# Top-1 expert layer: down products that keep the activations stationary, with the output bias as a row on every partition

## What was changed

The down product is made with the ReLU outputs as the stationary operand and the weights as the moving one, so that its result has tokens on partitions: two groups of 128 tokens, four products of 128 columns each, in place of four products of 256 columns. The second turning (turn_y) is gone, and so are the column tile y and the copy on ScalarE. The bias becomes a row of 128 values on every partition, loaded beside the down weights of each expert and copied with them (640 columns per block in place of 512); VectorE adds it and writes the output rows itself. Each of the two banks of yr_ps now holds the result of every second block. GpSimd's weight copy waits for the addition (r_copied) where it waited for the product (y_ready).

```diff
@@ -1746,6 +1746,17 @@
 WIDE = P + 4
 
 
+def expert_weights(nc, g, a):
+
+    made = Weights(nc, g, "f1_mlp", [("w1", [P, 32, P], a["f1_w1"]), ("b1", [P, 32], a["f1_b1"])])
+    down = g.area[:, made.end:made.end + 8 * (CH + P)].rearrange("p (e q) -> p e q", e=8)
+    made.tiles["w2"] = g.area[:, made.end:made.end + 8 * (CH + P)]
+    made.moves.append((down[:, :, 0:CH], a["f1_w2"].rearrange("p (e t) q -> p e (t q)", e=8)))
+    made.moves.append((down[:, :, CH:CH + P], a["f1_b2"].unsqueeze(0).to_broadcast([P, 8, P])))
+    made.all = 64
+    return made
+
+
 class Routed:
 
 
@@ -1755,7 +1766,7 @@
         self.rows, self.slot = make("rows", [P, NT, WIDE]), make("slot", [P, NT], mybir.dt.int32)
         self.expert = make("expert", [P, BLOCKS], mybir.dt.int32)
         self.ends, self.block_k = make("ends", [P, 8]), make("block_k", [P, BLOCKS])
-        self.b1, self.b2 = make("b1c", [P, BLOCKS, 4]), make("b2c", [P, BLOCKS])
+        self.b1 = make("b1c", [P, BLOCKS, 4])
         self.sent = nc.dram_tensor("f1_sent", [SLOTS, WIDE], F32, kind="Internal").ap()
         self.back = nc.dram_tensor("f1_back", [TOK + SLOTS, P], F32, kind="Internal").ap()
 
@@ -1960,24 +1971,23 @@
     per, wide = 4, BLOCK // P
     groups = [range(i, min(i + 3, BLOCKS)) for i in range(0, BLOCKS, 3)]
     with Stage(nc, name) as s:
-        w1, w2 = (w.tiles[x].rearrange("p t q -> p (t q)") for x in ("w1", "w2"))
+        w1, w2 = w.tiles["w1"].rearrange("p t q -> p (t q)"), w.tiles["w2"]
         xs, to = s.sb("xs", [P, SLOTS // P, WIDE]), s.sb("to", [P, SLOTS // P], mybir.dt.int32)
         xt, h = s.sb("xt", [P, 2, BLOCK]), s.sb("h", [P, 2, per, BLOCK])
-        y, yr = s.sb("y", [P, 2, BLOCK]), s.sb("yr", [P, 3, wide, P])
+        yr = s.sb("yr", [P, 3, wide, P])
         got = s.sb("got", [P, NT, P])
         own, expert = s.sb("own", [P, BLOCKS, 8]), s.sb("number", [P, BLOCKS])
-        b1m, b2m = s.sb("b1m", [P, BLOCKS, 4, 8]), s.sb("b2m", [P, BLOCKS, 8])
+        b1m = s.sb("b1m", [P, BLOCKS, 4, 8])
         step, blocks_ready = s.sem("step"), s.sem("blocks_ready")
-        wu, wd = s.sb("wu", [P, 4, CH]), s.sb("wd", [P, 4, CH])
+        wu, wd = s.sb("wu", [P, 4, CH]), s.sb("wd", [P, 4, CH + P])
         w_copied = s.sem("w_copied")
         xp, yr_ps = s.ps("xp", [P, 2, CH]), s.ps("yr_ps", [P, 2, CH])
-        yp, rp = yr_ps[:, 0, 0:BLOCK], yr_ps[:, 1, 0:BLOCK]
+        yp = lambda i, j: yr_ps[:, i % 2, j * P:(j + 1) * P]
         zp = s.ps("zp", [P, 4, CH])
         kept = lambda x: g.ctx.enter_context(nc.semaphore(f"{name}_{x}"))
         scattered, x_here = kept("scattered"), [s.sem(f"x_here{i}") for i in range(len(groups))]
         x_turned, x_copied = s.sem("x_turned"), s.sem("x_copied")
-        z_ready, relu_done, y_ready, y_copied = (s.sem(x) for x in ("z_ready", "relu_done", "y_ready", "y_copied"))
-        r_turned, r_copied = s.sem("r_turned"), s.sem("r_copied")
+        z_ready, relu_done, y_ready, r_copied = (s.sem(x) for x in ("z_ready", "relu_done", "y_ready", "r_copied"))
         to_ready, r_sent = s.sem("to_ready"), [kept(f"r_sent{u}") for u in range(3)]
         got_here = [s.sem(f"got_here{c}") for c in range(NCH)]
         o_turned, o_added = s.sem("o_turned"), s.sem("o_added")
@@ -1997,11 +2007,11 @@
                 pool.wait_ge(blocks_ready, 1)
 
                 def take_weights(i):
-                    first = pool.value_load(routed.expert[0:1, i:i + 1], min_val=0, max_val=7) * CH
+                    expert = pool.value_load(routed.expert[0:1, i:i + 1], min_val=0, max_val=7)
                     if i >= 4:
-                        pool.wait_ge(y_ready, i - 3)
-                    pool.tensor_copy(wu[:, i % 4, :], w1[:, bass.ds(first, CH)]).then_inc(w_copied, 1)
-                    pool.tensor_copy(wd[:, i % 4, :], w2[:, bass.ds(first, CH)]).then_inc(w_copied, 1)
+                        pool.wait_ge(r_copied, i - 3)
+                    pool.tensor_copy(wu[:, i % 4, :], w1[:, bass.ds(expert * CH, CH)]).then_inc(w_copied, 1)
+                    pool.tensor_copy(wd[:, i % 4, :], w2[:, bass.ds(expert * (CH + P), CH + P)]).then_inc(w_copied, 1)
 
                 for i in range(4):
                     take_weights(i)
@@ -2050,32 +2060,24 @@
 
                 def down(i):
                     pe.wait_ge(w_copied, 2 * i + 2)
-                    if i >= 1:
-                        pe.wait_ge(y_copied, i)
-                    for t in range(per):
-                        pe.wait_ge(relu_done, per * i + t + 1)
-                        mm = pe.matmul(yp, wd[:, i % 4, t * P:(t + 1) * P], h[:, i % 2, t, :],
-                                       start=t == 0, stop=t == per - 1)
+                    if i >= 2:
+                        pe.wait_ge(r_copied, i - 1)
+                    for j in range(wide):
+                        for t in range(per):
+                            if j == 0:
+                                pe.wait_ge(relu_done, per * i + t + 1)
+                            mm = pe.matmul(yp(i, j), h[:, i % 2, t, j * P:(j + 1) * P], wd[:, i % 4, t * P:(t + 1) * P],
+                                           start=t == 0, stop=t == per - 1)
                     mm.then_inc(y_ready, 1)
 
-                def turn_y(i):
-                    pe.wait_ge(y_copied, i + 1)
-                    if i >= 1:
-                        pe.wait_ge(r_copied, i)
-                    for j in range(wide):
-                        mm = pe.transpose(rp[:, j * P:(j + 1) * P], y[:, i % 2, j * P:(j + 1) * P], g.ident[:, :])
-                    mm.then_inc(r_turned, 1)
-
                 turn_x(0)
-                for i in range(BLOCKS + 2):
+                for i in range(BLOCKS + 1):
                     if i + 1 < BLOCKS:
                         turn_x(i + 1)
                     if i < BLOCKS:
                         up(i)
-                    if 1 <= i <= BLOCKS:
+                    if i >= 1:
                         down(i - 1)
-                    if i >= 2:
-                        turn_y(i - 2)
                 for c in range(NCH):
                     pe.wait_ge(got_here[c], 16)
                     if c >= 4:
@@ -2091,12 +2093,6 @@
 
             @block.scalar
             def _(act):
-                def rows(i):
-                    act.wait_ge(r_turned, i + 1)
-                    if i >= 3:
-                        act.wait_ge(r_sent[i % 3], 32 * (i // 3))
-                    act.copy(yr[:, i % 3, :, :], rp.rearrange("p (j d) -> p j d", d=P)).then_inc(r_copied, 1)
-
                 act.wait_ge(blocks_ready, 1)
                 for i in range(BLOCKS):
                     for t in range(per):
@@ -2105,10 +2101,6 @@
                             act.wait_ge(y_ready, i - 1)
                         act.activation(h[:, i % 2, t, :], zp[:, 2 * (i % 2) + t // 2, at(t)], ACT.Relu,
                                        bias=routed.b1[:, i, t:t + 1]).then_inc(relu_done, 1)
-                    if i >= 2:
-                        rows(i - 2)
-                for i in range(BLOCKS - 2, BLOCKS):
-                    rows(i)
                 norm.scalar(act)
 
             @block.vector
@@ -2133,10 +2125,7 @@
                 link(dve.tensor_tensor(b1m[:, :, :, :], own[:, :, :].unsqueeze(2).to_broadcast([P, BLOCKS, 4, e]),
                                        w.tiles["b1"].rearrange("p (e t) -> p t e", t=4).unsqueeze(1).to_broadcast(
                                            [P, BLOCKS, 4, e]), ALU.mult))
-                link(dve.tensor_reduce(routed.b1[:, :, :], b1m[:, :, :, :], AX.X, ALU.add))
-                link(dve.tensor_tensor(b2m[:, :, :], own[:, :, :],
-                                       w.tiles["b2"].unsqueeze(1).to_broadcast([P, BLOCKS, e]), ALU.mult))
-                dve.tensor_reduce(routed.b2[:, :], b2m[:, :, :], AX.X, ALU.add).then_inc(blocks_ready, 1)
+                dve.tensor_reduce(routed.b1[:, :, :], b1m[:, :, :, :], AX.X, ALU.add).then_inc(blocks_ready, 1)
                 dve.wait_ge(blocks_ready, 1)
 
                 def take_x(i):
@@ -2147,10 +2136,11 @@
 
                 def take_y(i):
                     dve.wait_ge(y_ready, i + 1)
-                    if i >= 2:
-                        dve.wait_ge(r_turned, i - 1)
-                    dve.tensor_scalar(y[:, i % 2, :], yp, routed.b2[:, i:i + 1], None,
-                                      ALU.add).then_inc(y_copied, 1)
+                    if i >= 3:
+                        dve.wait_ge(r_sent[i % 3], 32 * (i // 3))
+                    dve.tensor_tensor(yr[:, i % 3, :, :], yr_ps[:, i % 2, 0:BLOCK].rearrange("p (j d) -> p j d", d=P),
+                                      wd[:, i % 4, CH:CH + P].unsqueeze(1).to_broadcast([P, wide, P]),
+                                      ALU.add).then_inc(r_copied, 1)
 
                 def take_numbers(k):
                     dve.wait_ge(x_here[k], 16)
@@ -3075,10 +3065,7 @@
             qkv1 = weights("a1", "qkv", glu0.end, *((k, square) for k in ("wq", "wk", "wv")))
```

(5 more changed lines are left out.)

## What the kernel has to compute

```python
    def _L1_ffn_ref(x, router_w, W1, b1, W2, b2):
        ...
        final_e = _route(tokens, router_w)
        out = jnp.zeros_like(tokens)
        for e in range(E):
            h = jax.nn.relu(tokens @ W1[e] + b1[e])
            y = h @ W2[e] + b2[e]
            out = out + jnp.where((final_e == e)[:, None], y, 0.0)
        return out.reshape(Lx, Bx, D)
```

## The kernel as it stood

| | before |
|---|---|
| median of 3 executions | 2955.64 us |
| the profiled execution: its own time | 2958.96 us |
| the profiled execution: its span | 2957.1 us |
| granted TensorE clock, mean of the span | 0.928 |
| TensorE busy (matmul) | 2594.8 us, 88% |
| VectorE busy | 2195.1 us, 74% |
| ScalarE busy | 1969.4 us, 67% |
| GpSimd busy | 1432.4 us, 48% |

### Its profile

How to read it: one execution, slowest core, us unless ns; L and a number is a source line. 1 busy time by engine, 2 the same in 40 slices (tenths; PEclk the granted TensorE clock), 3 DMA queues, 4 the chain that set the end, 5 groups by cost and what they waited for, 6 DMA issues and landing times. The chain is left out here.

```text
span 2957.1 us, 45488 instructions
## 1 busy us (share of the span) xinstructions
PE 2594.8 (88%) x16456; PEld 1075.4 (36%) x16456; DVE 2195.1 (74%) x2684; ACT 1969.4 (67%) x3755; POOL 1432.4 (48%) x1994
## 2 busy tenths in 40 slices
PE   7899999999767789999999925876999999998887
PEld 3122222222257412222222214723555553443333
DVE  7999999996345499999999561266999995556467
ACT  4699999997233369999999702475777773227344
POOL 4666666651566366666665116514888881000000
PEclk9799999999978879999999957986999999999799
DMA  4211111113333411111111222112555550430000
GB/s 132 56 35 37 39 39 39 36 30 79 42 97 96 118 46 26 25 26 28 28 28 25 94 50 80 58 65 71 185 192 175 188 185 21 112 99 22 1 0 29
DMA packets 190220, 202.05 MB, mean 68 GB/s; under 512 B 69814, under 2 KB 143926, under 8 KB 189726
## 3 DMA queue, kind: packets, MB, share of 16 engines
q1 hardware_dynamic: 153518, 160.34, 18.4%
q0 software_dynamic: 36320, 38.76, 4.7%
q10 hardware_dynamic: 160, 0.07, 0.0%
HBM read 148.18 MB, written 46.45 MB: 66 GB/s over the span
## 5 line engine op out<-in xcount | busy, mean ns | idle before, releaser
L936 DVE TENSOR_REDUCE a_mx<-a_att_s 128x2 f32<-128x1024 f32 x930 | 1084.7, 1218 | 72.2 <-PE a_att_s L804 70.3
L915 ACT ACTIVATE a_att_pt<-a_att_st 128x512 f32<-128x512 f32 x2048 | 1085.3, 604 | 72.9 <-PE a_att_st L833 57.6
L833 PE MATMUL a_att_st<-a_qst,a_kst 50*128 50x512 bf16 x2048 | 649.9, 385 | 4.2 <-ACT a_att_pt L915 1.6
L820 PE MATMUL a_att_av<-a_att_pt,a_att_vst 128*32 128x256 f32 (+1 forms) x7168 | 628.5, 422 | 8.4
L804 PE MATMUL a_att_s<-a_kst,a_qst 48*128 48x512 bf16 x1984 | 563.9, 389 | 15.4 <-DVE a_mx L936 9.3
L833 PEld LDWEIGHTS a_att_st<-a_qst,a_kst 50*128 50x128 bf16 x2048 | 151.9, 94 | 544.0 <-ACT a_att_pt L915 453.3
L2648 POOL TENSOR_TENSOR g_xn<-m2s_hs,m2s_cb 128x1024 f32<-128x1024 f32 x128 | 298.8, 2359 | 70.7 <-DVE m2s_hs L2612 70.7
L2612 DVE TENSOR_TENSOR_SCAN m2s_hs<-m2s_da,m2s_bps 128x1024 f32<-128x1024 f32 x128 | 287.2, 2279 | 12.1 <-PE m2s_bps L2515 9.9
L820 PEld LDWEIGHTS a_att_av<-a_att_pt,a_att_vst 128*32 128x32 f32 x7168 | 143.1, 108 | 328.7 <-ACT a_att_pt L915 199.5
L2488 PE MATMUL m2s_yps<-g_xn,g_ident 128*128 128x512 f32 x512 | 241.7, 595 | 4.7 <-POOL g_xn L2648 4.7
L678 POOL TENSOR_TENSOR g_area<-g_area 128x512 f32<-128x512 f32 x248 | 172.4, 695 | 142.5 <-ACT g_area L906 127.9
(11 more groups left out here) (620 smaller groups left out, 3937.4 us busy)
## 6 DMA issues: line engine op xcount, KB each, us to landing
m2s_cb<-m_bc SPq DMA_DIRECT2D x128, 512.0 KB, 3.9
f_share<-f_comb_rows SPq DMA_DIRECT2D x128, 128.0 KB, 3.0
f_xs<-f_sent SPq DMA_DIRECT2D x20, 396.0 KB, 5.1
a_qst<-a_qstk POOLq DMA_DIRECT2D x122, 64.0 KB, 2.3
a_kst<-a_kstk POOLq DMA_DIRECT2D x122, 64.0 KB, 2.4
a_qstk<-a_qkv_part SPq DMA_DIRECT2D x16, 384.0 KB, 3.2
f_sent<-g_area SPq DMA_DIRECT2D x26, 198.0 KB, 2.5
a_kstk<-a_qkv_part SPq DMA_DIRECT2D x32, 128.0 KB
```

Of the source, the lines that this page charges most:

```text
L820: mm = pe.matmul(av[32 * gr:32 * gr + 32, at], vst[u][:, kt, h, :], pt[:, 4 * (kt % 4) + 2 * half + h, at], start=kt == 0, stop=kt == 7)
L833: pe.matmul(st[:, e % 3, :], kst[u][64 * h:64 * h + STACK, kt * P:(kt + 1) * P], qst[u][64 * h:64 * h + STACK, half * CH:(half + 1) * CH], ...
L915: act.activation(pt[:, e % 16, :], st[:, e % 3, :], ACT.Exp, scale=scale).then_inc(exp_done, 1)
L936: dve.tensor_reduce(mx[:, par, 2 * cut:2 * cut + 2], s1[:, cut % 2, :, :], AX.X, ALU.max).then_inc(s1_used, 1)
```

## A guess before measuring

TensorE was taken to bound the expert stage, GpSimd close behind. Turnings (4.6 us), the bank wait (0.4 us) and a shorter drain gave 7.4 us less, 6.6 if GpSimd bounds; forecast 2948.4 us, range 2945.5 to 2952.5.

## Timing with the edit

Change in run time: -0.21%.

| | before | after |
|---|---|---|
| median | 2957.71 us (17 runs, 2953.68 to 2961.2) | 2951.37 us (17 runs, 2950.27 to 2954.91) |
| ratio after / before, 95% interval | | 0.9979 [0.9972, 0.9987] |
| profiled execution: its own time | 2958.96 us | 2950.33 us |
| profiled execution: span | 2957.1 us | 2948.7 us |
| granted TensorE clock | 0.928 | 0.928 |

What follows compares the result with a forecast made beforehand.

Steps and rivals of the forecast that it cites:

- most likely case: Whole kernel: faster by over 0.2%, under 2949.7 us, chance 0.70; within 0.2% had 0.23, slower 0.07.
- TensorE bounds the blocks: Expert stage: TensorE's products follow one another without a gap, so it sets the 3.89 us of one block.
- The removed turning is 0.22 us a block: Each block of the expert stage: dropping turn_y takes 0.22 us off TensorE's 3.89 us.
- The down product stays as long: Each block: sixteen instructions of 128 columns take 1.76 us, eight of 256 took 1.72 us; a block takes 3.67 to 3.7 us.
- GpSimd is the next bound: Each block: GpSimd's 3.58 us grow by 0.1 to 0.2 us to 3.7 to 3.8 us, still under 3.89.
- The wait for the PSUM bank of the block before: At the last down product: it no longer waits for that bank, some 0.4 us.
- The last addition starts 5.1 us earlier: End of the stage: the last addition would start at about 1894.4 us in place of 1899.5 us.
- the scatters of block 21 start right after its addition: Drain: they start near 1893.4 us; the last scatter begins at about 1897.2 to 1898 us, where it began at 1904.6.
- The strongest way to a slower kernel: Down product: weight loads of 0.14 us that don't hide make it 2.24 us, a block 4.2 us, the kernel about 2960 us.

## Afterwards

### Why the prediction came out nearly right

The main cause of the measured gain is that the second turning no longer stands in TensorE's queue. The expert stage is 5.9 us shorter, measured from the first bias addition to the last row scatter: 89.02 us before, 83.12 us after. With the old down product kept and only the turning left out it took 82.93 us, and the kernel 2951.24 us. The gain has two parts: the 23 blocks follow each other faster, since TensorE has less to do in each (3.15 us), and the drain, the end of the stage in which the last rows leave, is shorter (2.75 us). The medians of the whole kernel differ by 6.3 us (2957.71 to 2951.37 us, ratio 0.9979, 0.9972 to 0.9987). The prediction said 7.2 us less than the 2955.64 us of its three runs, 2948.4 us, with a range (2945.5 to 2952.5 us) that holds the measured time. Of the 3.0 us between 2948.4 and 2951.37 us, 2.1 us are no step of the prediction: the kernel before has its median at 2957.71 us over 17 runs. Its most likely case, faster by over 0.2%, is met by the ratio only barely (0.21%, interval 0.13 to 0.28%), and its bound of 2949.7 us by the absolute time not at all.

- TensorE bounds the blocks. Right. With two spare turnings a block put back on TensorE, whose result nobody reads, a block went from 3.73 to 3.95 us and the stage grew by 4.36 us, 20 times 0.22 us; the kernel took 2954.99 us.
- The removed turning is 0.22 us a block. Right: in the changed kernel the turning of x and the up product follow the down product at once.
- The down product stays as long, so a block takes 3.67 to 3.7 us. This step failed by a small amount, and it is the largest miss of the sum. Sixteen instructions of 128 columns took 1.78 us where eight of 256 took 1.72 us. A block took 3.73 us. The old down product with the turning left out took 3.68 us a block. The prediction had 1.76 us for the sixteen in one sentence, and then took the whole 21 x 0.22 = 4.6 us as gain and subtracted nothing. From the addition of block 0 to that of block 21 there are 20 turnings less, 4.4 us, and 21 down products longer by 0.06 us, 1.2 us; the measured net gain was 3.15 us (81.30 to 78.15 us).
- Per instruction that is 1.78 / 16 = 0.111 us for 128 columns and 1.72 / 8 = 0.215 us for 256, so halving the columns doesn't quite halve the time. The Trainium skill, TensorE: Matmul & The Clock Gate, section "Wait — 56ns, not 53.3ns?", has a fixed cost of about 2.5 ns per matmul at the full clock on top of its columns, measured for bf16. The granted clock was 1.00 in the blocks of both kernels (1815 to 1895 us). The trace agrees in direction, not in size: eight more instructions would be an estimated 0.02 us by that figure, and 0.06 us were measured. Where the other 0.04 us go, the products themselves or their weight loads, no run here tells apart.
- GpSimd is the next bound, close behind. Right. With its weight copy 0.1 us shorter a block still took 3.73 us and the stage still 83.12 us. Its own cycle in the changed kernel is 3.69 us, 0.04 us under TensorE's, where the prediction had 3.7 to 3.8 us.
- The wait for the PSUM bank of the block before, some 0.4 us at the last down product, is saved. It is, but it was 0.57 us from start to start (0.41 us is what the profile shows as idle), and in the changed kernel saving it is worth nothing: with one bank for all blocks the last down product started 0.73 us late and the last scatter didn't move (83.12 us), since the rows of block 21, the last but one, set the end. In the kernel before the wait did lie ahead of these rows, as their turning stood behind the product that waited. With the second turning kept, a second bank alone might have brought some 0.57 us; this is an estimate from the trace, and no run has it.
- The last addition starts 5.1 us earlier, and in the drain the scatters of block 21 start right after its addition. The last addition came 4.0 us earlier on the clock of the stage (83.89 us after the first one, then 79.94 us). The drain is right in its mechanism and nearly half of the gain: from the addition of block 21 to the last scatter 7.72 us passed before and 4.97 us after. Before, the turning and the copy of its rows stood in their queues behind the down product of block 22. With the signal of block 21 held until that product was done the last scatter came 1.78 us later; the other 0.97 us are read from the traces. Laid on the clock of the kernel before, the scatters of block 21 began at 1894.9 us, not at 1893.4 us, 1.5 us late; 1.2 us of this are the longer down products. The other 0.3 us can't be laid to one term. The scatter followed the end of the addition by 0.76 us, which the prediction's words, right after, leave out, though the kernel before has the same gap (0.75 us behind its copy).
- The strongest way to a slower kernel was weight loads of 0.14 us that don't hide behind products of 128 columns. They do: the sixteen pairs ran at 0.111 us each, with no idle time of TensorE between them, so the eight more loads of a block cost at most the 0.06 us above.

So 7.4 us were expected of the stage and 5.9 us came. The whole kernel gained 0.4 us more than that by its medians, which lies within the interval (3.8 to 8.3 us) and has no cause shown here.

### What to carry to other kernels

When a product is followed by a turning of its result, making the activations the stationary operand gives the result turned already, for the price of twice the instructions and weight loads with half the columns in each; here sixteen float32 instructions of 128 columns cost 0.06 us more than eight of 256, against 0.22 us saved. Look at the drain of a software pipeline for itself: an operation of an earlier block that stands in an in-order queue behind a product of a later block can cost its wait in full at the end, however little it costs in the steady part (1.78 us here). And name the block whose result releases the last work of the slowest engine, since a saving behind it is worth nothing: here 0.73 us on the product of block 22 moved nothing, while 1.78 us on the rows of block 21 moved the end by as much.

### What the runs showed that was not expected

- Leaving the second turning out and keeping all else gave the same time as the change, 2951.24 against 2951.37 us, although its blocks were 0.05 us shorter (its output values stand turned within a block). ScalarE's copy of block 20 waited for the ReLU of block 22 in the same queue, 1.98 us from the end of the bias addition (1890.81) to the start of the copy (1892.79), and GpSimd's six last scatters of 1.26 us each carried that delay to the end.
- In the changed kernel the scatter of block 21 started 0.76 us after the end of the addition that released it (1892.64 to 1893.40), while that of block 20, which had also waited, started 0.28 us after its addition (1889.13 to 1889.41). The kernel before shows the same 0.75 us ahead of block 21 (1900.09 to 1900.84). The other kernels with the new down product and an undelayed block 21 have it too. Block 21 is one of every third block ahead of which GpSimd's program also waits for row numbers (to_ready); whether that makes the half microsecond was not tested.
- Unchanged code ahead of the stage moved single executions by a good part of the gain that was to be measured: one and the same product of the first layer started at 936.9 to 938.9 us in the seven traces, and the stage at 1804.95 to 1808.32 us. Distances from one event of the stage to another repeated to 0.01 us: 83.12 us in three kernels.
